# Last mixer's tree: opening reordered, two levels added by VectorE, three dummies less

**Trace summary.** The page is one execution under the profiler, slowest core; times in us unless marked ns, Lnnn a source line. Parts: engine busy times, 40 slices in busy tenths (PEclk is TensorE's granted clock), DMA queues, the critical chain, the costliest instruction groups (busy, mean ns, idle before and its releaser), DMA issues.

```text
span 316.8 us, 7824 instructions; the slowest of 8 cores (314.9 to 316.8 us)
## 1 busy us (share of the span) xinstructions
PE 275.8 (87%) x3199; PEld 187.6 (59%) x3199; DVE 179.3 (57%) x526; ACT 151.2 (48%) x276; POOL 29.3 (9%) x57
## 2 busy tenths in 40 slices
PE   3799999989798978999989899988897899898893
PEld 2456874655465647998555456644556687684351
DVE  4365887155567363212564554745666695963673
ACT  6436664557342455454424644453547682521361
POOL 5002551000000007000000010000021000010210
PEclk9999999999999999999999999999999899999999
DMA  8999999500000000000000000000000000000000
GB/s 186 306 325 348 327 340 347 199 0 2 2 0 2 2 0 4 1 0 2 0 2 2 0 0 3 2 2 3 0 0 4 2 3 2 2 4 2 2 0 18
DMA packets 2307, 19.38 MB, mean 61 GB/s; under 512 B 224, under 2 KB 864, under 8 KB 1376
## 3 DMA queue, kind: packets, MB, share of 16 engines
q1 hardware_dynamic: 2272, 18.89, 18.3%
HBM read 18.76 MB, written 0.13 MB: 60 GB/s over the span
## 4 chain that ended last, share of the span: by engine, by line
PE 66%; DVE 20%; ACT 6%; issue 5%; DMA 1%; DVEq 1%; SPq 0%; ACTq 0%
PE PS L322 8%; PE PS L1797 6%; PE PS L1818 5%; PE PS L1326 3%; PE PS L1245 3%; PE PS L1209 2%; PE PS L1336 2%; PE PS L2186 2%; PE PS L934 2%; PE PS L935 2%; PE PS L1302 2%; DVE turned L1440 2%; PE PS L941 1%; PE PS L2174 1%; DMA masks<-in_masks 1%
## 5 line engine op out<-in xcount | busy, mean ns | idle before, releaser
L322 PE MATMUL PS<-masks 128*128 128x512 bf16 x189 | 50.9, 385 | 7.8 <-DVE ss L2521 1.1
L182 ACT ACT_TABLE_LOAD x32 | 41.1, 1283 | 1.3 <-PEq L2929 0.7
L322 PEld LDWEIGHTS PS<-masks 128*128 128x128 bf16 x189 | 16.1, 99 | 31.8 <-DVE mv L390 6.1
L1426 ACT ACTIVATE big<-PS 128x1536 f32<-128x1536 f32 (+2 forms) x15 | 17.6, 1194 | 21.4 <-PE PS L1326 21.4
L1245 PE MATMUL PS<-masks 128*128 128x256 bf16 (+1 forms) x104 | 19.6, 287 | 2.4 <-DVE qk L1444 1.5
L1844 ACT ACTIVATE big<-PS,w_l_attend 128x256 f32<-128x256 f32 x32 | 13.6, 477 | 10.5 <-PE PS L1818 10.5
L1440 DVE TENSOR_REDUCE turned<-PS 128x4 f32<-128x512 f32 (+1 forms) x16 | 14.6, 953 | 6.9 <-PE PS L1302 6.9
L1818 PE MATMUL PS<-UT,w_l_up 128*128 128x256 f32 x64 | 15.4, 384 | 0.9 <-ACT big L1844 0.9
L1245 PEld LDWEIGHTS PS<-masks 128*128 128x128 bf16 x104 | 9.2, 97 | 10.8 <-issue 3.8
L1797 PEld LDWEIGHTS PS<-w_l_down,big 128*128 128x128 f32 x128 | 15.3, 192 | 0.3
L1797 PE MATMUL PS<-w_l_down,big 128*128 128x128 f32 x128 | 15.4, 275 | 0.0
(11 more groups left out here) (411 smaller groups left out, 559.5 us busy)
## 6 DMA issues: line engine op xcount, KB each, us to landing
w_l_up<-in_l_up SPq DMA_DIRECT2D x2, 2048.0 KB, 32.8
w_l_down<-in_l_down SPq DMA_DIRECT2D x2, 2048.0 KB, 38.8
w_l<-in_l SPq DMA_DIRECT2D x1, 3041.5 KB, 53.7
w_l_experts<-in_l_experts SPq DMA_DIRECT2D x1, 3038.0 KB, 14.7
w_l_attend<-in_l_attend SPq DMA_DIRECT2D x1, 1724.0 KB, 21.6
w_l_mixer<-in_l_mixer SPq DMA_DIRECT2D x1, 913.0 KB, 46.3
w_l_mixer<-in_l_mixer SPq DMA_DIRECT2D x1, 689.0 KB, 16.0
masks<-in_masks SPq DMA_DIRECT2D x1, 272.0 KB, 4.1
```

The costliest lines, as they stand in the source:

```text
L182: act.preload_act_table(func)
L322: pe.matmul(self.PS[:, bank, :], self.ident_bf[:], self.masks[:, 0:512].bitcast(BF16), start=True, stop=True)
L1426: act.activation(ex[g % 2][:, :, c0:c1], PS[:, base:base + 4, c0:c1], ACT.Exp, scale=scale).then_inc(exp_ready, 1)
```

**Timings so far.**

| what | value |
|---|---|
| median time, 3 runs | 319.21 us (318.92 to 319.29) |
| the profiled execution's own time | 318.59 us |
| its span, core 7 (the slowest; 314.9 to 316.8 us on all) | 316.8 us |
| busy: PE, DVE, ACT | 87%, 57%, 48% |
| the chain that ended last | PE 66%, DVE 20%, ACT 6%, issue 5% |
| stretch of `l3tree` and its finish, core 7 | about 236 to 268 us |
| PE busy in 252.5 to 261.7 us (9.20 us), core 7 | 9.20 us |
| VectorE busy in the same stretch | 8.61 us |
| PE busy in 281 to 289 us (8.00 us), core 7 | 7.77 us |
| granted TensorE clock, 244.5 to 248.3 us, core 7 | 0.55 |
| the same, in 244.5 to 246.4 and 246.4 to 248.3 us, cores 0 to 6 | 1.00 |

**Task.**

```python
def _gsa(q, k, v, s, g):
    def step1(hk, t):
        q_t, k_t, s_t, g_t = t
        hk = hk * jnp.exp(g_t)[:, :, None, :] + k_t[..., :, None] * s_t[..., None, :]
        ok = jnp.einsum('bhk,bhkm->bhm', q_t, hk)
        return (hk, ok)
    ...
    qv = jax.nn.softmax(ok, axis=-1)
    ...                     # step2: hv = hv*exp(g) + s*v, ov = qv . hv
q = jax.nn.silu(x @ Wq).reshape(b, n, H, DK)
k = jax.nn.silu(x @ Wk).reshape(b, n, H, DK)
v = (x @ Wv).reshape(b, n, H, DK)
log_f = jax.nn.log_sigmoid(x @ Wf1 @ Wf2).reshape(b, n, H, M)
s = 1.0 - jnp.exp(log_f)
```

**Modification.** On TensorE, `cross(0)` moves ahead of the first `spread_rows`, which now waits for a second mask; `cross(7)` moves ahead of `add(5)`; `add(6)` and `add(7)` are gone. On ScalarE, the copies of level 0 move ahead of the copy of the high pairs. On VectorE, `grow(0)` is split around the mask of the high pairs, and that mask is split in two; levels 6 and 7 are added to `start` in SBUF, and level 7's product goes to a buffer of its own. On the way back, the dummy matmuls of steps 5, 6 and 7 are gone.

```diff
@@ -2012,7 +2012,7 @@
 
     w, PS, big = net.w, net.PS, net.big
     M, DK, HP, H, HALF = 64, 16, 4, 8, 512
-    LEVELS, MASKED_LEVELS, LAST = 8, 6, 7
+    LEVELS, MASKED_LEVELS, LAST, ADDED = 8, 6, 7, 6
     FULL = HP * TOK
 
     def flat(ap):
@@ -2040,7 +2040,7 @@
         net.room, [HALF, HALF, FULL, HALF, HALF, HALF, HALF, HALF, LEVELS * P])
     nil, start = kept[1][:, 0:TOK].bitcast(BF16), soft_slots
     narrow_rows = net.RT[:]
-    scaled_soft = [scaled0, scaled1]
+    scaled_soft, last_weighted = [scaled0, scaled1], scaled1
     q_rows, k_rows, qk_rows = (a.rearrange("p (g t) -> p g t", g=2) for a in (q_flat, k_flat, qk_flat))
     v_by_level = v_flat.rearrange("p (l c) -> p l c", l=LEVELS)
     soft, soft_s = (flat(big[:, 4 * i:4 * i + 2, :]) for i in range(2))
@@ -2179,11 +2179,7 @@
                 pe.wait_ge(weighed, l + 1)
                 for i in range(2):
                     bank, src = PS[:, 6 + i, :], weighted[l % 2][:, i * TOK:(i + 1) * TOK]
-                    if l == LAST:
-                        ins = pe.matmul(bank.rearrange("p (s c) -> p s c", s=2)[:, :, P:TOK], w["ident"][:], src.rearrange("p (s c) -> p s c", s=2),
-                                        start=False, stop=True, skip_group_check=True)
-                    else:
-                        ins = pe.matmul(odd(bank, l), w["ident"][:], packed(src, l), start=False, stop=False, skip_group_check=True)
+                    ins = pe.matmul(odd(bank, l), w["ident"][:], packed(src, l), start=False, stop=l == ADDED - 1, skip_group_check=True)
                 ins.then_inc(added, 1)
 
             pe.wait_ge(k_copied, 4)
@@ -2208,30 +2204,33 @@
                 return ins
 
             turn(0)
+            pe.wait_ge(last_taken, 1)
+            cross(0)
+            pe.wait_ge(high_masked, 2)
             pe.wait_ge(multiplied, 1)
             spread_rows(0)
-            pe.wait_ge(last_taken, 1)
-            cross(0)
             turn(1)
             spread_rows(1).then_inc(spread, 1)
-            for l in range(1, LEVELS):
-                if l + 1 < LEVELS:
-                    turn(l + 1)
+            for l in range(1, LAST):
+                turn(l + 1)
                 cross(l)
                 if l == 1:
                     pe.wait_ge(cleared, 1)
                     pe.wait_ge(started, 1)
                     for t in range(NT):
                         pe.matmul(PS[:, 6 + t, :], net.ident_bf[:], nil, start=True, stop=False, skip_group_check=True)
+                elif l == LAST - 1:
+                    cross(LAST)
                 add(l - 1)
-            add(LAST)
 
         @block.scalar
         def _(act):
-            def save(l):
+            def save_q(l):
                 if l:
                     act.wait_ge(q_mul, l)
                 act.activation(packed(sources[l], l), even(suffix if l else source_all, l), ACT.Identity).then_inc(q_saved, 1)
+
+            def save_p(l):
                 if l:
                     act.wait_ge(p_mul, l)
                 act.activation(packed(prefixes[l], l), odd(prefix, l), ACT.Identity).then_inc(p_saved, 1)
@@ -2244,44 +2243,56 @@
 
             act.wait_ge(decay_ready, 2)
             act.wait_ge(s_ready, 1)
+            save_q(0)
+            save_p(0)
             act.wait_ge(high_ready, 1)
             act.activation(high_pairs[:, :, :, 2, :], PS[:, 4:8, 0:384].rearrange("p j (g l c) -> p j g l c", g=2, l=3)[:, :, :, 2, :],
                            ACT.Identity).then_inc(high_taken, 1)
-            save(0)
             act.wait_ge(last_ready, 1)
             act.activation(last_pairs, PS[:, 0:4, 0:TOK].rearrange("p j (g c) -> p j g c", g=2), ACT.Identity).then_inc(last_taken, 1)
             for l in range(LEVELS):
                 take_turned(l)
                 if l + 1 < LAST:
-                    save(l + 1)
+                    save_q(l + 1)
+                    save_p(l + 1)
             load_table(net, act, ACT.Exp)
 
         @block.vector
         def _(dve):
             masks = w["tree_masks"]
 
-            def grow(l):
+            def factors(l):
                 r = 1 << l
                 p_even, p_odd, q_even = even(prefix, l), odd(prefix, l), even(suffix, l)
-                if l == 0:
-                    dve.wait_ge(suffixed, 1)
                 ends, starts = p_even[:, :, r - 1:r], p_odd[:, :, r - 1:r]
                 if l == LAST - 1:
                     p_odd, ends, q_even, starts = p_odd[:, 1::2], ends[:, 1::2], q_even[:, 0::2], starts[:, 0::2]
-                shape = list(p_odd.shape)
+                return p_odd, ends, q_even, starts
+
+            def grow_q(l):
+                _, _, q_even, starts = factors(l)
+                if l == 0:
+                    dve.wait_ge(suffixed, 1)
                 dve.wait_ge(q_saved, l + 1)
-                dve.tensor_tensor(q_even, q_even, bc(starts, shape), ALU.mult).then_inc(q_mul, 1)
+                dve.tensor_tensor(q_even, q_even, bc(starts, list(q_even.shape)), ALU.mult).then_inc(q_mul, 1)
+
+            def grow_p(l):
+                p_odd, ends, _, _ = factors(l)
                 dve.wait_ge(p_saved, l + 1)
                 dve.wait_ge(q_mul, l + 1)
-                dve.tensor_tensor(p_odd, p_odd, bc(ends, shape), ALU.mult).then_inc(p_mul, 1)
+                dve.tensor_tensor(p_odd, p_odd, bc(ends, list(p_odd.shape)), ALU.mult).then_inc(p_mul, 1)
                 dve.wait_ge(p_mul, l + 1)
+
+            def grow(l):
+                grow_q(l)
+                grow_p(l)
 
             def weigh(l):
                 dve.wait_ge(crossed, l + 1)
-                if l >= 2:
+                if 2 <= l < LAST:
                     dve.wait_ge(added, l - 1)
                 if l == LAST:
-                    dve.tensor_tensor(weighted[l % 2].rearrange("p (s c) -> p s c", s=HP), PS[:, 2 * (l % 2), :].rearrange("p (s c) -> p s c", s=HP),
+                    dve.tensor_tensor(last_weighted.rearrange("p (s c) -> p s c", s=HP), PS[:, 2 * (l % 2), :].rearrange("p (s c) -> p s c", s=HP),
                                       of_tile(prefix, 1), ALU.mult).then_inc(weighed, 1)
                 else:
                     dve.wait_ge(p_saved, l + 1)
@@ -2292,20 +2303,29 @@
             dve.wait_ge(low_ready, 1)
             dve.tensor_tensor(low_pairs.rearrange("p j g l c -> p j g (l c)"), PS[:, 0:4, :].rearrange("p j (g c) -> p j g c", g=2),
                               bc(masks[:, 0:4 * M].unsqueeze(1).unsqueeze(1), [P, 4, 2, 4 * M]), ALU.mult).then_inc(low_masked, 1)
+            grow_q(0)
             dve.wait_ge(high_ready, 1)
             dve.wait_ge(high_taken, 1)
-            dve.tensor_tensor(high_pairs.rearrange("p j g l c -> p j g (l c)")[:, :, :, 0:2 * M],
-                              PS[:, 4:8, 0:384].rearrange("p j (g c) -> p j g c", g=2)[:, :, :, 0:2 * M],
-                              bc(masks[:, 4 * M:6 * M].unsqueeze(1).unsqueeze(1), [P, 4, 2, 2 * M]), ALU.mult).then_inc(high_masked, 1)
-            grow(0)
+            for j in (0, 2):
+                dve.tensor_tensor(high_pairs[:, j:j + 2].rearrange("p j g l c -> p j g (l c)")[:, :, :, 0:2 * M],
+                                  PS[:, 4 + j:6 + j, 0:384].rearrange("p j (g c) -> p j g c", g=2)[:, :, :, 0:2 * M],
+                                  bc(masks[:, 4 * M:6 * M].unsqueeze(1).unsqueeze(1), [P, 2, 2, 2 * M]), ALU.mult).then_inc(high_masked, 1)
+            grow_p(0)
             weigh(0)
             grow(1)
             dve.wait_ge(spread, 1)
             dve.tensor_tensor(start, flat(PS[:, 6:8, :]), source_all, ALU.mult).then_inc(started, 1)
-            for l in range(1, LEVELS):
+            for l in range(1, ADDED):
                 if l + 1 < LAST:
                     grow(l + 1)
                 weigh(l)
+            weigh(LAST - 1)
+            dve.wait_ge(weighed, LAST)
+            dve.tensor_tensor(odd(start, LAST - 1), odd(start, LAST - 1), packed(weighted[(LAST - 1) % 2], LAST - 1), ALU.add).then_inc(started, 1)
+            weigh(LAST)
+            dve.wait_ge(weighed, LEVELS)
+            dve.wait_ge(started, 2)
+            dve.tensor_tensor(of_tile(start, 1), of_tile(start, 1), last_weighted.rearrange("p (s c) -> p s c", s=HP), ALU.add).then_inc(started, 1)
 
     net.section()
     with net.stage("l3soft", "finished turned top_ready centred exp_ready v_ready v_taken rest_lin rest_taken back scaled slots_ready") as (
@@ -2350,8 +2370,8 @@
 
         @block.vector
         def _(dve):
-            dve.wait_ge(added, LEVELS)
-            dve.wait_ge(started, 1)
+            dve.wait_ge(added, ADDED)
+            dve.wait_ge(started, 3)
             for t in range(NT):
                 dve.tensor_tensor(of_tile(acc, t), of_tile(flat(PS[:, 6:8, :]), t), of_tile(start, t), ALU.add).then_inc(finished, 1)
             for t in range(NT):
@@ -2420,7 +2440,7 @@
 
             for n in range(LEVELS):
                 back_pairs(n)
-                if n >= 2:
+                if 2 <= n < 5:
```

**After the run.** Faster: a run takes 0.67% less time than it did.

The changed kernel takes 317.27 us (median of 4 runs, 316.84 to 317.34); the kernel before took 319.25 us beside it. The ratio is 0.9933, with a 95% interval of 0.9921 to 0.9945: faster by 1.98 us, and clear of noise. This ratio and those of the experiments leave out executions in which other things disturbed a die; the medians of the experiments' times do not.

What follows compares the result with a forecast made beforehand. The prediction took the last mixer's chain of waits as the bound, with nothing behind waiting for anything else. Gains of 0.5, 0.85 and 0.6 us add to 1.95 us, giving 317.3 us, range 316.3 to 318.7.

Steps and rivals of the forecast that it cites:

- opening: Start of the last mixer: mask in halves starts TensorE's turn earlier, the first product follows at once; gain 0.5 us.
- end of the tree: Last mixer: VectorE's weighings and additions of levels 6 and 7 set the finish, not TensorE's additions; gain 0.85 us.
- way back: Last mixer, after the tree: two of three removed dummies lie on the chain with 0.32 us each; gain 0.6 us.
- the first turn: Last mixer's start: TensorE's turn needs only the first half of the high pairs' mask, about 0.6 us earlier.
- only shifts: Middle of the last mixer's tree: levels take the same work of both nearly full engines and move in time unchanged.
- nothing behind waits for anything but the mixer's chain: Behind the last mixer: no later work waits for anything else; no gain of its own was forecast there.
- The rival, the clock: End of tree and way back: idle TensorE brings the slowest core two 1.7 us stretches, 320.6 us; chance of slower 0.07.

Runs made afterwards that it cites:

- the opening alone: Kernel before with only `cross(0)` and level 0's copies moved ahead, `grow(0)` and the high pairs' mask split; ratio 0.999 (0.9976 to 1.0004).

**Why the prediction was right, and which of its steps were wrong.**

The forecast was 317.3 us, from gains of 0.5 us (opening), 0.85 us (end of the tree) and 0.6 us (way back), in all 1.95 us. The kernel took 317.27 us, 1.98 us less than before. The total is right; its parts are not, and that the errors cancel is luck. Cores compared at the same instructions gained 1.89 us: 0.11 us from the opening, 1.13 us from the end of the tree, 0.25 us on the way back, 0.36 us in the last experts' stage, whose code the change leaves alone, and 0.04 us that the parts leave over.

Below, "zeroing" is the pair of matmuls in the tree that clears the two sum banks, and "finish" is the addition of the old values to the sums, the first step behind the tree.

**The main cause** is that TensorE no longer adds levels 6 and 7. With this part alone (VectorE adding both levels to the old values, level 7's product ahead of level 5's addition and in a buffer of its own) the stretch from the zeroing to the finish took 13.92 us instead of 15.05 us, and the time's ratio was 0.9947 (0.9924 to 0.997), which also holds the 0.36 us of the last experts. With only the order changed and both additions left to TensorE, the stretch took 15.25 us and the kernel was slower (1.0015, 1.0004 to 1.0025).

**The end of the tree: right mechanism, size off by 0.28 us.** The forecast said that VectorE's two weighings and two additions, from the start of level 6's weighing on, would set the finish in place of TensorE's additions, and they did: TensorE's last addition ended at 265.12 us, the finish began at 265.82 us. The forecast put this chain at 3.1 us, with 0.1 us behind each operation; it took 2.85 us, where the way to the finish had taken 3.97 us before. An addition behind its own operand's product waited 0.03 to 0.04 us, not 0.1 us, and level 7's weighing, which needs nothing of level 6's addition, started 0.08 us before that one ended.

**The opening: the first turn was right, what follows was not.** With the mask in halves, the first turn came 0.61 us earlier, where 0.6 us was forecast. The step that failed is that the middle "only shifts". The product that gives the old values now waits 0.27 us for TensorE's second spreading, so the zeroing came 0.34 us earlier and not 0.5 us. Behind it VectorE halts for 0.47 us between two growths of level 2 where it had 0.1 us, and 0.23 us of the gain were gone by the finish. With the opening alone the mixer kept 0.11 us, and the time's ratio was 0.999 (0.9976 to 1.0004). The halt isn't a wait for data: one more instruction ahead of the tree on VectorE, in the changed kernel, took it away (13.94 us instead of 14.15 us from zeroing to finish).

**The way back: the term of 0.6 us was sized wrongly.** It counted each of two dummies on the chain with its 0.32 us. In the kernel before, the weight loads of the diagonal's matmuls began together with the dummy (both at 281.92 on core 3) and ran under it. Without the dummy they lie open, and the diagonal's matmuls take 0.54 us of the chain instead of 0.34 us. So each dummy gave back 0.12 us, and two gave 0.25 us. With the dummies alone removed two cores showed just that (13.61 us instead of 13.86 us from the first matmuls of the way back to the copy of its output), six showed less, and the time didn't move (1.0006, 0.9991 to 1.002). The Trainium skill, page "TensorE: Matmul & The Clock Gate", section "Step-by-step: what each phase is for", says that a weight load is pulled ahead of the matmuls in flight, so that it runs beside them. The rows agree: the load's row begins with the dummy's, 0.22 us ahead of the matmul that uses it.

**What the forecast lacked: 0.36 us behind the mixer.** It said that nothing behind waits for anything but the mixer's chain. But adding instructions to VectorE's list moved a halt of 0.36 us out of the last norm. With the kernel before and one idle write more on VectorE, late, the last experts took 11.96 us instead of 12.32 us too. It made good what the way back fell short by (0.6 - 0.25 = 0.35 us), which is chance. The opening's shortfall (0.5 - 0.11 = 0.39 us) and the surplus at the end of the tree (0.28 us) cancel in part as well.

**The rival, the clock, didn't come.** The forecast's way to a slower kernel was that TensorE, idle for longer, would run two stretches at a lower clock on the slowest core, each costing about 1.7 us, for a time of 320.6 us. In the trace of the changed kernel no core has such a stretch in the mixer. Cores 1 and 5 have one at 85 to 89 us and core 7 one at 180 to 183 us, long ahead of it; core 1 is the slowest. In the kernel before, core 7 had one, in the tree's opening, and it cost 1.6 us there (first pair to zeroing 13.21 us, where the median core took 11.62 us). Apart from the last 6 us of the span, where every core had a lowered clock, the slowest core had one such stretch in all eight traces, before, after and in the experiments. So it stands in the times before and after alike. A lowered clock in the tree's opening showed on 2 of 40 cores in the traces of the five kernels with the old opening, and on none of 24 with the new one. That is too few to say that the opening cures it.

**What to carry to other kernels.**

Where TensorE runs a stretch without a gap, take work off it; here, reordering work that it still had to do gave nothing. A dummy matmul in front of matmuls with few columns may hide their weight loads, so count what will lie open without it before counting its length as a gain. And when a stage that nobody touched gets 0.36 us faster or slower, add one idle instruction to an engine's list and measure again before looking for a reason in the change.

**What the runs showed of the hardware that was not expected.**

VectorE halts for about 0.36 us at certain positions of its instruction list, whatever the instruction there waits for. It did so at the last norm in the three kernels whose VectorE list was that of before (12.32 us from the first relu of the last experts to the norm), and at the prefix growth of level 2 in the two kernels with the new opening and no further write. One instruction more moved each of them to where VectorE was waiting or busy anyway, and 0.36 us and 0.2 us were gone. In the kernel before with one late write more, the halt can still be seen inside a wait for TensorE: two semaphore waits that VectorE had started 0.07 us apart now start 0.43 us apart.

Each of these 40 halts (five kernels, eight cores) was followed by one packet of the queue q14, of kind instruction, 0.63 to 0.69 us behind the start of the instruction that had halted on 33 cores and 0.77 to 0.93 us on seven. The Trainium skill, page "Runtime: NRT & Kernel Launch", section "Instruction fetch mechanics", says that an engine's instructions are refilled in blocks of 16 KiB, and that crossing a block's border costs a bump of a DMA queue's tail, which is mostly hidden. The packets agree with a border. Its cost is hidden here only where the engine has something else to wait for or is still busy: on core 1 of the kernel before, a packet at 252.49 us goes with no idle time over 0.11 us on VectorE around it. Where nothing covers it, it was 0.36 us. The block's size differs: q14 moved 0.08 MB in 10 packets over the whole kernel, 8 KB each, while q8 moved 0.41 MB in 25 packets, 16 KB each. That q14 is VectorE's own queue is inferred. Its packets move with VectorE's list, and between its last two packets (252.49 and 311.82 us on core 1) the trace of the kernel before has 128 instructions of VectorE on each of the eight cores. That a border causes the halt is inferred as well, from the packets.
